# Experts and combination as one stage, with expert slots ordered by level and rows fetched ahead

**Trace summary.** How to read it: one execution, slowest core, us unless ns; L and a number is a source line. 1 busy time by engine, 2 the same in 40 slices (tenths; PEclk the granted TensorE clock), 3 DMA queues, 4 the chain that set the end, 5 groups by cost and what they waited for, 6 DMA issues and landing times. The chain is left out here.

```text
span 1441.0 us, 26645 instructions
## 1 busy us (share of the span) xinstructions
PE 1239.3 (86%) x9905; PEld 532.6 (37%) x9905; DVE 676.0 (47%) x1456; ACT 1181.8 (82%) x1425; POOL 207.3 (14%) x257
## 2 busy tenths in 40 slices
PE   4458999899899999989999999999988537999897
PEld 2223333233232323233333223233322226888554
DVE  4737336515716435473432533322245356666376
ACT  2368999999999999999999999999999317888210
POOL 2300000100100101000000010000000003555475
PEclk9769999999999999999999999999999856999999
DMA  5464132523503403142151144331301154556454
GB/s 151 140 192 123 57 92 60 132 60 74 138 25 74 128 20 112 43 129 86 61 131 46 37 110 103 74 99 35 74 30 63 41 219 163 157 160 153 103 158 134
DMA packets 73965, 143.54 MB, mean 100 GB/s; under 512 B 22576, under 2 KB 42432, under 8 KB 71552
## 3 DMA queue, kind: packets, MB, share of 16 engines
q1 hardware_dynamic: 53072, 95.16, 23.6%
q0 software_dynamic: 16096, 45.84, 11.2%
q10 hardware_dynamic: 4688, 1.06, 0.4%
HBM read 97.95 MB, written 44.04 MB: 99 GB/s over the span
## 5 line engine op out<-in xcount | busy, mean ns | idle before, releaser
L745 ACT ACTIVATE a_probs<-psum 128x1024 f32<-128x1024 f32 x1088 | 1017.4, 1047 | 24.3 <-PE psum L1105 15.0
L1130 PE MATMUL psum<-a_probs,V 128*32 128x512 f32 (+3 forms) x5120 | 584.0, 542 | 10.8 <-DVE a_probs L789 5.1
L1105 PE MATMUL psum<-q_rows,k_rows 32*128 32x512 f32 (+3 forms) x2560 | 277.6, 448 | 77.4 <-ACT a_probs L745 66.1
L789 DVE TENSOR_TENSOR a_probs<-a_probs,a_cap 128x1024 f32<-128x1024 f32 (+1 forms) x160 | 161.6, 1012 | 329.0 <-ACT a_probs L745 328.1
L1105 PEld LDWEIGHTS psum<-q_rows,k_rows 32*128 32x128 f32 x2560 | 116.6, 184 | 356.8 <-ACT a_probs L745 274.0
L1130 PEld LDWEIGHTS psum<-a_probs,V 128*32 128x32 f32 x5120 | 111.8, 108 | 167.9 <-issue 128.9
L688 POOL DMA_DIRECT2D q_parts<-p_outq x40 | 21.1, 534 | 519.8 <-DVEq L929 519.6
L1548 PE MATMUL psum<-e_xsT,work 128*128 128x128 f32 x640 | 89.5, 284 | 0.3
L1454 POOL DMA_INDIRECT work<-xn_rows,token x80 | 75.7, 946 | 88.9 <-PE psum L1536 51.7
L1464 ACT COPY work<-W 128x770 f32 x80 | 66.7, 834 | 22.5 <-DVE work L1513 11.5
L1548 PEld LDWEIGHTS psum<-e_xsT,work 128*128 128x128 f32 x640 | 79.2, 195 | 5.7 <-issue 3.7
(11 more groups left out here) (187 smaller groups left out, 1029.0 us busy)
## 6 DMA issues: line engine op xcount, KB each, us to landing
q_rows<-q_parts SPq DMA_DIRECT2D x256, 64.0 KB, 2.6
k_rows<-k_parts SPq DMA_DIRECT2D x64, 256.0 KB, 5.1
q_parts<-p_outq POOLq DMA_DIRECT2D x56, 256.0 KB, 4.1
k_rows<-k_parts SPq DMA_DIRECT2D x64, 192.0 KB, 3.7
sorted_y<-work SPq DMA_DIRECT2D x80, 128.0 KB
k_rows<-k_parts SPq DMA_DIRECT2D x64, 128.0 KB, 2.4
W<-experts SPq DMA_DIRECT2D x2, 3465.0 KB, 12.1
X<-x SPq DMA_DIRECT2D x8, 512.0 KB, 10.7
```

The source lines that it names most:

```text
L745: nc.scalar.activation(probs[:, u % P_BUFS], psum[:, s * 2:s * 2 + 2, :], ACT.Exp, scale=SCALE).then_inc(exp_rdy, 1)
L789: done = nc.vector.tensor_tensor(squares, squares, cap[:, None, None, :].to_broadcast([P, REP, len(pieces), P]), ALU.min)
L1105: done = nc.tensor.matmul(out[:, at_:at_ + BLK - lo], k_rows[TILE_ROWS[head], i * P:(i + 1) * P], q_rows[TILE_ROWS[head], lo:BLK], start=( ...
L1130: done = nc.tensor.matmul(psum[head * VC:(head + 1) * VC, ACC, lo:BLK], V4[:, b * QT + i, k, V_AT[h]:V_AT[h] + VC], probs[:, u % P_BUFS, h ...
```

**Old kernel.**

| what | before |
|---|---|
| median of 3 runs (lowest, highest) | 1444.45 us (1441.52, 1446.7) |
| the profiled execution: its time, its span | 1442.79 us, 1441.0 us |
| busy in the span: TensorE matmul, ScalarE, VectorE, GpSimd | 86%, 82%, 47%, 14% |
| routing: first constant load issued, first gather of rows by GpSimd | 1168.31, 1204.18 us |
| experts: first down matmul, last one | 1212.60, 1342.34 us |
| four tiles in a row: starts of their down matmuls' weight loads | 1212.39, 1214.17, 1215.71, 1217.26, 1218.99 us |
| the eight batches of picks in routing: the matmuls' starts | 1186.90, 1188.71, 1190.58 ... 1199.93 us |
| combination: first matmul, end of the last | 1346.07, 1427.05 us |

**Reference program.**

```python
x = x + attention(layernorm(x))                       # 2 x 2048 tokens, 16 heads, causal
xf = layernorm(x).reshape(-1, 256)                    # 4096 tokens
weights, idx = gate(xf)                               # 2 of 16 experts for each token
h1 = einsum('td,edi->tei', xf, We1) + be1             # INTER = 128
h3 = einsum('td,edi->tei', xf, We3) + be3
yo = einsum('tei,eid->ted', silu(h1) * h3, We2) + be2
y = einsum('te,ted->td', combine(weights, idx), yo)
z = silu(xf @ ws1 + bs1) * (xf @ ws3 + bs3) @ ws2 + bs2    # two shared experts
x = x + y + z
```

**Patch.**

`experts` and `combine` become one stage, `mixture`, with no meeting of the engines between them. The slots are given in levels: first the first tile of every expert, then every second tile, and so on. `route` therefore computes for each pick its expert's tile at that level, gets the expert of a tile by a second small matmul per pick, and computes for each block of 512 tokens how many rounds of stores must have landed before the block's picked rows can be fetched (`stored`). The ring of gathered rows has 24 places instead of 4, and GpSimd fetches picked rows, for up to four blocks ahead, as soon as their level is stored. `xn_turned` is loaded in pieces of a block through two buffers instead of in whole during routing. VectorE adds the shared bias row by row between tiles of experts. Loops of TensorE and VectorE over the tiles are written out. During attention ScalarE's queue starts three copies that fill `sorted_y` with rows of the input.

```diff
+RING, X_BUFS, PICK_BUFS, XT_BUFS = 4, 24, 4, 2
...
+            sp.wait_ge(filled, FILLS * 16)
...
+                    for x, r in enumerate(range(0, SLOTS, TOKENS)):
+                        if t == first[8 + 8 * x]:
+                            size = min(TOKENS, SLOTS - r)
+                            act.dma_start(sorted_y[r:r + size, :], some_rows[0:size, :]).then_inc(filled, 16)
...
+                        then(red(code[:, m, tiles], pos, AX.X, ALU.max))
...
-            for dst, src in ((upper[:], w["upper"]), (upto[:], w["upto"].partition_broadcast(P)),
-                             (column[:], w["column"].partition_broadcast(P)),
-                             (tile_no[:], w["tile_no"].partition_broadcast(P)), (index[:], w["index"])):
+            for dst, src in ((upper[:], w["upper"]), (order[:], w["order"].partition_broadcast(P)),
+                             (column[:], w["column"].partition_broadcast(P)), (index[:], w["index"])):
                 sp.dma_start(dst, src).then_inc(const_in, 16)
             sp.dma_start(W[:, EARLY_EXPERTS:, :],
                          w["experts"][EARLY_EXPERTS:].rearrange("e p n -> p e n")).then_inc(weights_in, 16)
-            sp.dma_start(b2, w["b2"].rearrange("e d -> (e d)").partition_broadcast(P)
+            sp.dma_start(b2[:], w["b2"].rearrange("e d -> (e d)").partition_broadcast(P)
                          .rearrange("p (e d) -> p e d", d=DIM)).then_inc(b2_in, 16)
-            sp.dma_start(XT[:], xn_turned).then_inc(turned_in, 16)
...
+            then(tt(bound, order[:, None, None, :].to_broadcast(both16), code[:, :, :, None].to_broadcast(both16),
+                    ALU.is_gt))
+
+            then(red(so_far[:], psum[:, 1, :].rearrange("p (j t e) -> p j e t", t=BT, e=EXPERTS), AX.X, ALU.add))
+            for j in range(1, BLOCKS):
+                then(tt(so_far[:, j, :], so_far[:, j, :], so_far[:, j - 1, :], ALU.add))
+            then(nc.vector.tensor_scalar(levels_i[:], so_far[:], float(ET - 1), None, ALU.add))
+            then(nc.vector.tensor_scalar(levels_i[:], levels_i[:], ET.bit_length() - 1, None, ALU.logical_shift_right))
+            then(nc.vector.tensor_copy(levels[:], levels_i[:]))
+            then(red(level[:], levels[:], AX.X, ALU.max))
+            then(tt(levels[:], level[:, :, None].to_broadcast([P, BLOCKS, EXPERTS]),
+                    n_tiles[:, None, :].to_broadcast([P, BLOCKS, EXPERTS]), ALU.min))
+            then(red(tiles_to[:], levels[:], AX.X, ALU.add))
+            then(nc.vector.tensor_scalar(rounds[:], tiles_to[:], float(RING - 1), None, ALU.add))
+            then(nc.vector.tensor_scalar(rounds[:], rounds[:], RING.bit_length() - 1, None, ALU.logical_shift_right))
+            then(nc.vector.tensor_scalar(stored[:], rounds[:], 16, 16, ALU.mult, ALU.add))
+
             dve.wait_ge(rank_rdy, 1)
-            then(nc.vector.scalar_tensor_tensor(out=place, in0=first[:, None, :].to_broadcast(all16),
-                                                scalar=float(ET), in1=ranks, op0=ALU.mult, op1=ALU.add))
-            then(tt(pos, one[:], place[:, None, :, :].to_broadcast(both16), ALU.mult))
-            then(red(slotf[:], pos, AX.X, ALU.add))
-            then(nc.vector.tensor_copy(slot[:], slotf[:]))
-            nc.vector.tensor_scalar(low_bits[:], slot[:], ET - 1, None, ALU.bitwise_and)
-            then(nc.vector.tensor_scalar(high_bits[:], slot[:], ET.bit_length() - 1, None, ALU.logical_shift_right))
+            then(tt(pos, one[:], ranks[:, None, :, :].to_broadcast(both16), ALU.mult))
+            then(red(rank[:], pos, AX.X, ALU.add))
+            then(nc.vector.tensor_copy(rank_i[:], rank[:]))
+            nc.vector.tensor_scalar(low_bits[:], rank_i[:], ET - 1, None, ALU.bitwise_and)
+            then(nc.vector.tensor_scalar(high_bits[:], rank_i[:], ET.bit_length() - 1, None, ALU.logical_shift_right))
+            then(nc.vector.tensor_copy(own_level[:], high_bits[:]))
+            then(tt(bound, bound, own_level[:, :, :, None].to_broadcast(both16), ALU.add))
+            then(tt(bound, bound, n_tiles[:, None, None, :].to_broadcast(both16), ALU.min))
             nc.vector.tensor_copy(within[:], low_bits[:])
-            then(nc.vector.tensor_copy(tile_at[:], high_bits[:]))
...
+            then(red(tile_of[:], bound, AX.X, ALU.add))
+            nc.vector.tensor_copy(tile_at[:], tile_of[:])
+            then(nc.vector.scalar_tensor_tensor(out=heads[:], in0=low[:], scalar=0.0, in1=expert[:], op0=ALU.is_equal,
+                                                op1=ALU.mult))
...
-            wide = [P, E_TILES, EXPERTS]
-            then(tt(owner, end[:, None, :].to_broadcast(wide), tile_no[:, :, None].to_broadcast(wide), ALU.is_le))
-            then(red(owner_f[:], owner, AX.X, ALU.add))
-            then(nc.vector.tensor_scalar(tile_expert[:], owner_f[:], float(EXPERTS - 1), None, ALU.min))
-
+            then(nc.vector.scalar_tensor_tensor(out=slot[:], in0=tile_of[:], scalar=float(ET), in1=low[:], op0=ALU.mult,
+                                                op1=ALU.add))
             dve.wait_ge(pair_used, BATCHES + BATCH_BUFS)
+            then(nc.vector.tensor_copy(tile_expert[:], owners))
...
+                        last = nc.tensor.matmul(owners, heads[:, n, k * TT + t:k * TT + t + 1], hit[:, HITS:],
...
+            for j in range(BLOCKS):
+                if j + XT_BUFS < BLOCKS:
+                    sp.wait_ge(up_rdy, (j + 1) * SHARED)
+                    sp.dma_start(XT[:, :, j % XT_BUFS, :], turned[:, :, j + XT_BUFS, :]).then_inc(XT_in[j + XT_BUFS], 16)
+                sp.wait_ge(both_rdy, BT * (j + 1))
+                sp.dma_start(out_rows[j // BPB, j % BPB], X[:, j * BT:(j + 1) * BT, :]).then_inc(out_done, 16)
...
-                if t >= RING:
-                    pool.wait_ge(tr_rdy, t - RING + 3)
+                if t >= X_BUFS:
+                    pool.wait_ge(tr_rdy, t - X_BUFS + 3)
                 nc.gpsimd.indirect_dma_start(
-                    xs[:, t % RING, :], None,
-                    xn_rows, bass.IndirectOffsetOnAxis(ap=token[:, t:t + 1], axis=0)).then_inc(x_in[t % RING], 16)
+                    xs[:, t % X_BUFS, :], None,
+                    xn_rows, bass.IndirectOffsetOnAxis(ap=token[:, t:t + 1], axis=0)).then_inc(x_in[t % X_BUFS], 16)
+            for j in range(BLOCKS):
+                upto = pool.value_load(stored[0:1, j:j + 1], min_val=2 * 16, max_val=16 * (ROUNDS + 1))
+                for r in range(RING):
+                    pool.wait_ge(y_out[r], upto)
+                pool.sem_inc(level_rdy, 1)
+                pool.wait_ge(level_rdy, j + 1)
+                if j >= PICK_BUFS:
+                    pool.wait_ge(both_rdy, BT * (j - PICK_BUFS + 1))
+                for t in range(BT):
+                    for n in range(TOP):
+                        nc.gpsimd.indirect_dma_start(
+                            picked[:, j % PICK_BUFS, n, t, :], None,
+                            sorted_y, bass.IndirectOffsetOnAxis(ap=slot[:, n, j * BT + t:j * BT + t + 1], axis=0)
+                        ).then_inc(fetched[j], 16)
...
-            with dve.Fori(0, ROUNDS - 1) as g:
-                for r in range(RING):
-                    through(g, r, ahead=True)
-            for r in range(RING):
-                through(ROUNDS - 1, r, ahead=r + 2 < RING)
+            dve.wait_ge(bias_in, 16)
+            for t in range(E_TILES):
+                through(*divmod(t, RING), ahead=t + 2 < E_TILES)
+                if 0 <= t - X_BUFS < TILES:
+                    row = X[:, t - X_BUFS, :]
+                    nc.vector.tensor_tensor(row, row, bias[:], ALU.add).then_inc(bias_rdy, 1)
+
+            dve.sem_inc(gated_rdy, 2)
+            dve.sem_inc(y_used, 2)
...
+                dve.wait_ge(bias_rdy, BT * (j + 1))
+                dve.wait_ge(down_rdy, (j + 1) * SHARED + 2)
+                nc.vector.tensor_tensor(rows, rows, y_sum[j % 2], ALU.add).then_inc(y_used, 1)
...
-            with pe.Fori(0, ROUNDS - 1) as g:
-                for r in range(RING):
-                    t = g * RING + r
-                    transpose(t + 2, g + (r + 2) // RING, (r + 2) % RING)
-                    up(t + 1, (r + 1) % RING)
-                    down(t, r)
-            for r in range(RING):
-                t = (ROUNDS - 1) * RING + r
-                if r + 2 < RING:
-                    transpose(t + 2, ROUNDS - 1, r + 2)
-                if r + 1 < RING:
-                    up(t + 1, r + 1)
-                down(t, r)
...
-                nc.vector.tensor_tensor(rows, rows, bias[:, None, :].to_broadcast([P, BT, DIM]),
-                                        ALU.add).then_inc(bias_rdy, 1)
-                dve.wait_ge(bias_rdy, j + 1)
...
+            for t in range(E_TILES):
+                if t + 2 < E_TILES:
+                    transpose(t + 2)
+                if t + 1 < E_TILES:
+                    up(t + 1)
+                down(t)
...
+            shared_up(0, 0, 0)
```

(150 more changed lines are left out.)

152 lines of the change are left out of this document (32 added, 120 removed).

**After the run.** The kernel now needs 2.0% more time.

| what | before | after |
|---|---|---|
| median | 1444.65 us (4 runs) | 1473.89 us (4 runs, 1473.62 to 1474.76) |
| ratio to before, 95% interval | | 1.0205 (1.0186 to 1.0224) |
| the profiled execution: its time, its span | 1442.79, 1441.0 us | 1473.62, 1471.7 us |

The kernel became 29 us slower. The two spans differ by 30.7 us. The table cuts both at the same events: the first constant load of routing, the first gather of rows, VectorE's additions that finish a tile of experts (80 of them, counted from 0), and TensorE's first matmul of the shared experts.

A forecast was written before the change was run, and what follows sets the result against it. The prediction took TensorE to bound both merged stages; gains of 2.5, 1.8, 1.2, 0.5 and 5 us against costs of 4.5 in routing and 2.5 for the fill summed to -4.0, so about 1441 us, range 1430 to 1452.

The forecast's parts named there:

- TensorE bounds both stages, so early fetches and a deeper ring win nothing by themselves: Experts and combination: TensorE sets the pace, so fetching picked rows early and a deeper input ring bring almost nothing.
- The border of the stages, -2.5 and -1.8: Between experts and combination: TensorE's 3.0 us stand falls to some 0.5, and its first sixteen matmuls take 1.8 us less.
- One bias addition less at the end, -1.2: End of the combination: a bias addition of 1.15 us leaves VectorE's tail, counted as 1.2 us won.
- Written-out loops, -5: Experts' loop: unrolling TensorE's and VectorE's loops may give back some 0.25 us a round of four tiles, estimated -5 us.
- The longer counting ahead of the picks' batches, +3.5 and +0.5: Routing on VectorE: more passes behind the ranks, about +3.5 us; 4 us of counting ahead fill 3.57 idle, +0.5.
- less 0.5 for a constant load: Before routing: one constant load fewer, 0.5 us won.
- The owner passes that go, -1: Routing, behind the last batch of picks: the owner passes are dropped, 1 us won.
- The second small matmul per pick, +1.5: Routing: it lifts TensorE's 1.25 us a batch to about 2, against a pace of 1.87, costing 1.5 us.
- The fill copies, +2.5: Attention: filling the sorted rows moves 10 MB, the second fill beside short steps with one step of lead; cost 2.5 us.
- the strongest way to the other side: Attention and loops: the fill delays short steps' row loads some 10 us, unrolling gives nothing, and the kernel takes about 1453 us.

**Why the prediction was wrong.**

The forecast was 1441 us, a small gain, by a sum of gains and costs around a stage that TensorE bounds. The kernel took 1473.9 us, 29 us more than before. **The main cause is two costs of about the same size that the sum had small.** In routing, a matmul whose stationary operand has one column was put beside each matmul with 128 columns, and cost 11 to 13 us: with the column repeated 128 times the kernel fell from a ratio to the kernel before of 1.0205 to 1.0114. A 4 MB copy started at the first of four short attention steps cost 10 to 12 us: with that copy alone moved to a long step, the ratio was 1.0124. A third, VectorE's bias additions among the experts, cost 3.4 us over 24 tiles, some 4.6 over all 32 by estimate, and gave back 1.2 at the end; with them alone put back, the ratio was 1.0169.

- **TensorE bounds both stages, so early fetches and a deeper ring win nothing by themselves: nothing here speaks against it.** Before, VectorE's additions of the picked rows waited 0.3 us in all. With the copy moved, the column repeated, the additions put back and two loads started later, and all the early fetching in place, the ratio to the kernel before was 1.0008 (0.9996 to 1.0021). But the busy share that the forecast rests on, 19.93 of 20 us, doesn't show that a stage can't get slower: with the tiles 10% further apart TensorE still counted as busy for 37.91 of 38 us.
- **The border of the stages, -2.5 and -1.8: right.** TensorE stood 2.9 us less, and its first sixteen matmuls took 7.13 us instead of 8.73. It had stood only 0.1 us, and the granted clock while they ran was 1.00, the level of 2.4 GHz, where it had a mean of 0.83 before (1346 to 1356 us).
- **One bias addition less at the end, -1.2: right in size, but the price was left out.** The sum took the gain and asked for no cost; VectorE is busy for 12.59 of 20 us among the experts, which looks like room. But the addition stood ahead of the gating, whose result TensorE's next matmul waits for. The 32 tiles beside it went from 1.65 to 1.81 us apart, 5.3 us in all; with the additions back in the combination, 3.2 of them came back. Most of the other 2.1 is a wait for stores of results in the last eight of these tiles, which the slower pace had hidden. The step that failed is a term left at nothing without a reason: a wait of 0.19 us for the gating stood in every tile, although VectorE was idle for 37% of the time.
- **Written-out loops, -5: wrong.** The first 24 tiles, with no additions beside them, took 39.52 us before and 40.12 after. The tiles that are further apart than the quick ones were not the loop's cost; they are still there in written-out code (1.54 to 2.05 us between tiles).
- **The longer counting ahead of the picks' batches, +3.5 and +0.5, less 0.5 for a constant load: right.** This stretch grew by 3.9 us, in which the constants came 0.8 us earlier. The owner passes that go, -1: right too, since without the small matmuls the stretch from the first batch to the list of tokens took 17.37 us against 18.52 before.
- **The second small matmul per pick, +1.5: the first large miss.** The forecast raised TensorE's 1.25 us a batch to about 2 us, barely over the 1.87 us of the other engines. A batch took 3.2 us. What failed is the overlap: the small matmul was priced as if its weight load would run beside the matmul ahead of it. With one column beside 128, the loads started only as the matmul in front was nearly through, and a pair took 0.40 us. With 128 columns in both, each load started together with the matmul in front, a pair took 0.20 us at the same granted clock of 0.50, and the pace of the other engines was kept.
- **The fill copies, +2.5: the second large miss, though the way of it was foreseen.** The forecast named the copy beside the short steps and gave 10 us only as the strongest way to the other side. ScalarE stood 10.03 us at exactly that place. The signs were in the trace of the kernel before: steps of some 10 us whose rows, 1 MB, are asked for one step ahead. The key rows asked for beside the copy landed after 9.0 to 14.5 us, and with the copy moved after 1.9 to 2.1. Beside the moved copy loads of 256 KB took up to 19.2 us, but in a step of 61 us ScalarE waited at most 0.2 us for that. The Trainium skill, "DMA: Bandwidth & Descriptors", under "Issuing engines are not separate DMA queues", says that transfers started by different engines run on the same 16 DMA engines and interleave. By that rule, the trace agrees: the copy was started by ScalarE and the rows by SyncE, the DMA engines were 95% busy over 10 us, and the rows landed late.
- **Not in the sum at all: the pieces of turned rows, +2.8.** The load of 4 MB went from routing, where nothing waited for it, to 1 MB directly ahead of the first gather. Starting them three tiles later took the first tile back from 12.8 to 9.5 us.

By the stretches, the differences to the forecast are about: small matmuls +10, copy +7.5, the 32 tiles beside the additions +5, loops +6, first loads +3, and 2 us of a later start of attention, which lie in the spread of single executions. Together that is 34 us, which with the forecast of -4 gives the measured 29 to 31.

Open is what holds the last tiles of experts, 0.7 us slower in the changed kernel and 2.8 us with the copy, the column, the additions and the two loads altered. Part of it is read from the traces: the last eight gathers of rows land late, after 4.1 to 9.5 us in the kernel with all four altered, where others take some 3.2, and with 24 places they are started beside the stores that VectorE then waits for. The early fetches of picked rows follow directly behind; no run separates the two or tells why these gathers are slow. Open too is why one column costs what it does.

**What to carry to other kernels.**

Price an added matmul not by its columns but by what it does to the matmuls around it: here weight loads no longer hid when stationary operands of one column and of 128 alternated, and padding the narrow one to 128 columns halved the time of the pair (no width in between was tried). Place a bulk copy by the shortest step whose loads it meets, not by the stage's average of DMA use. And before work goes into an engine's "idle" time, look whether it will stand ahead of an instruction that the bounding engine waits for, as the additions did ahead of the gating; that they would be free behind it was not tried.

**What the runs showed of the hardware.**

- A pair of bf16 matmuls with stationary operands of 128 and 1 columns (160 and 80 moving columns) took 0.40 us, and with 128 and 128 columns 0.20 us, both at a granted clock of 0.50, the level of 1.2 GHz; at 1.00 the pair of 128 and 128 took 0.11 us. The weight load of one column took 0.08 us, not much less than the 0.10 us of one of 128.
- The granted clock stayed at 0.50 over 25 us of pairs of 128 and 1 columns, in all of which TensorE counted as busy (1203.4 to 1228.4 us); with 128 and 128 columns it was 0.50 from 1203.3 to 1207 us, 0.57 to 1209 and 1.00 to 1216.
- One 4 MB copy from DRAM to DRAM landed in 16.8 us, and loads of 64 KB started beside it took 9.0 to 14.5 us instead of some 2. Beside the same copy in a step of 61 us loads of 256 KB took up to 19.2 us, and ScalarE waited at most 0.2 us.
- Around a stand of TensorE of some 10 us the granted clock was 0.55 in one stretch of 10 us and 0.76 in the next, before it was 1.00 again.
- The first gather took 5.59 to 6.38 us in six executions with 1 MB of loads beside it, and 2.74 us in the one with only the two small ones.
- The last eight of 80 gathers of 128 rows landed late in both kernels: after up to 5.9 us in the kernel before and up to 9.5 in the one with four parts altered, against some 3, with the DMA engines 98% busy at 107 GB/s in the latter.
